# Softmax row sums out of the matmul: feature 0 as a column of ones in a two-layer graph network on eight cores

**Profile.** How to read it: one execution, slowest core, us unless ns; L and a number is a source line. 1 busy time by engine, 2 the same in 40 slices (tenths; PEclk the granted TensorE clock), 3 DMA queues, 4 the chain that set the end, 5 groups by cost and what they waited for, 6 DMA issues and landing times.

```text
span 593.8 us, 6725 instructions; the slowest of 8 cores (585.3 to 593.8 us)
## 1 busy us (share of the span) xinstructions
PE 515.7 (87%) x2282; PEld 421.3 (71%) x2282; DVE 472.5 (80%) x613; ACT 328.9 (55%) x443; POOL 329.0 (55%) x243
## 2 busy tenths in 40 slices
PE   4269898887989899979999999998998698969894
PEld 3246676776878687858888888886886486857673
DVE  3137999896989999896686475699899989798955
ACT  3556736655665846635545663465744474737611
POOL 0114999899999966555237020353355636557581
PEclk9678898899999999989999999999898899989998
DMA  7999997999999999956893977951514433220000
GB/s 224 222 298 329 291 318 186 297 317 309 255 287 321 319 283 288 285 190 208 274 309 151 330 284 230 323 173 71 214 33 179 116 141 110 103 72 1 0 1 36
DMA packets 30098, 124.37 MB, mean 209 GB/s; under 512 B 3824, under 2 KB 5104, under 8 KB 24432
## 3 DMA queue, kind: packets, MB, share of 16 engines
q1 hardware_dynamic: 30064, 123.95, 66.0%
HBM read 123.41 MB, written 0.52 MB: 209 GB/s over the span
## 4 chain that ended last, share of the span: by engine, by line
POOLq 31%; PE 23%; issue 15%; DVE 14%; POOL 6%; DMA 6%; DVEq 2%; ACT 2%; SPq 0%; ACTq 0%
PE bank_l L482 13%; POOLq L957 12%; POOLq L959 12%; PE bank_a L482 7%; DVE part_lo L585 5%; POOLq L997 5%; DMA pieces<-in_rows 4%; DVE product L649 3%; POOL deg_left L972 2%; DMA raw<-in_blocks 2%; DVE nodes L639 2%; DVE agg L599 2%; POOL dinv L964 2%; PE bank_e L510 1%; POOLq L999 1%
## 5 line engine op out<-in xcount | busy, mean ns | idle before, releaser
L585 DVE TENSOR_TENSOR part_lo<-raw,part_hi 128x1024 fp32r<-128x1024 f32 (+1 forms) x104 | 185.9, 1788 | 54.7 <-ACT part_hi L832 54.2
L832 ACT ACTIVATE part_hi<-raw 128x1024 fp32r<-128x1024 f32 (+1 forms) x104 | 143.6, 1387 | 122.6 <-POOL raw L942 39.1
L955 POOL TENSOR_TENSOR deg_left<-deg_left,raw 128x512 f32<-128x512 f32 (+1 forms) x100 | 177.3, 1773 | 20.6 <-DMA raw<-in_blocks 6.7
L482 PE MATMUL bank_l<-part_hi,sta_hi 128*128 128x512 f32 x288 | 119.4, 415 | 31.8 <-ACT sta_hi L839 11.7
L482 PE MATMUL bank_a<-part_hi,sta_hi 128*128 128x512 f32 x272 | 111.5, 410 | 27.6 <-DVE agg L599 12.8
L482 PE MATMUL bank_l<-part_lo,sta_hi 128*128 128x512 f32 x288 | 116.3, 405 | 0.0
L482 PE MATMUL bank_l<-part_hi,sta_lo 128*128 128x512 f32 x288 | 116.1, 404 | 0.0
L482 PE MATMUL bank_a<-part_hi,sta_lo 128*128 128x512 f32 x272 | 109.6, 403 | 0.0
L482 PE MATMUL bank_a<-part_lo,sta_hi 128*128 128x512 f32 x272 | 109.1, 401 | 0.0
L817 ACT ACTIVATE pieces<-pieces 128x1024 f32<-128x1024 f32 (+3 forms) x80 | 77.7, 971 | 31.7 <-DMA pieces<-in_rows 30.9
L482 PEld LDWEIGHTS bank_l<-part_hi,sta_hi 128*128 128x128 f32 x288 | 56.7, 197 | 47.6 <-DVE part_lo L585 20.6
(11 more groups left out here) (108 smaller groups left out, 641.9 us busy)
## 6 DMA issues: line engine op xcount, KB each, us to landing
pieces<-in_rows SPq DMA_DIRECT2D x66, 512.0 KB, 9.8
raw<-in_blocks SPq DMA_DIRECT2D x64, 512.0 KB, 10.0
raw<-in_blocks SPq DMA_DIRECT2D x32, 1024.0 KB, 7.3
raw<-in_own SPq DMA_DIRECT2D x8, 1024.0 KB, 5.0
pieces<-in_rows SPq DMA_DIRECT2D x8, 256.0 KB, 10.6
nodes<-in_xt SPq DMA_DIRECT2D x4, 512.0 KB, 9.6
nodes<-in_x SPq DMA_DIRECT2D x2, 1024.0 KB, 9.4
nodes<-in_x SPq DMA_DIRECT2D x1, 2048.0 KB, 15.2
```

The costliest lines, as they stand in the source:

```text
L482: ins = pe.matmul(banks[h][:], sta[:, s, h * P:(h + 1) * P], mov[:, cols], start=first and n == 0, stop=last and n == len(order) - 1)
L585: dve.tensor_tensor(part(part_lo, u), source(u), part(part_hi, u).bitcast(F32), ALU.subtract).then_inc(lo_ready, 1)
L832: act.activation(part(part_hi, u), source(u), ACT.Copy).then_inc(hi_ready, 1)
L955: ins = pool.tensor_tensor(to, p, q, ALU.add)
```

**Starting point.**

| what | before |
|---|---|
| median of 3 runs | 595.36 us (594.54 to 595.71) |
| the profiled execution's span, slowest core | 593.8 us |
| busy: TensorE, VectorE, ScalarE, GpSimd | 515.7, 472.5, 328.9, 329.0 us |
| TensorE busy in 400 to 572 us of the span | 147.6 us of 172 us |
| VectorE, GpSimd busy in the same stretch | 161.4, 95.6 us |
| GpSimd additions to `e_sum` (L995), 430.8 to 575.3 us | 58.8 us in 31 |
| row-sum matmuls (L446), inside the last unit | 0.94 us |

**Reference program.**

```python
deg = jnp.sum(adj, axis=1); dinv = (deg + 1.0) ** (-0.5)
aug = dinv[:, None] * (adj + jnp.eye(n)) * dinv[None, :]
x = layernorm(x + relu(aug @ x @ weight))                    # layer 0
type_sum = adj @ x
attn_a = sigmoid(concat([type_sum, x]) @ Wa.T + ba)          # gates; attn_b the same with Wb
h = x @ W_sa
scores = (h @ a_left)[:, None] + (h @ a_right)[None, :]
e = where(adj != 0, exp(-leaky_relu(scores, 0.01)), 0.0)
x_a = e / (sum(e, axis=1) + 1e-05) @ h
x_b = adj @ (x @ W_gcnb) + b_gcnb
x = layernorm(x + sigmoid(attn_a * x_a + attn_b * x_b))      # layer 1
```

**Change tried.** After the normalisation, feature 0 of each row is overwritten by 1.0. As a row's features add up to 0, `x @ w` equals the sum over features 1 to 255 with row 0 of the weight subtracted from every row; so row 0 is subtracted from the score rows and gate rows (VectorE) and from `wgc` and `wsa` (GpSimd, after `own_half`), where it becomes zero. Row 0 of what the E units add up is then the sum of `e`; four matmuls with the first unit column turn it into a column. `own_first` keeps the true feature 0 of the core's own rows for the last residual. `e_rows` and its semaphore go. The coefficients (`own_coef`) are now worked out after the last unit.

```diff
             def own_outputs():
-                pe.wait_ge(late_in, 16 * len(late))
+                pe.wait_ge(weights_ready, 1)
...
             def own_row_sums():
-                pe.wait_ge(esum_done, CHUNKS)
-                for r in range(RT):
-                    ins = pe.matmul(bank_a[1][:, r:r + 1], e_sum[:, r * P:(r + 1) * P], ones[:, 0:1], start=True, stop=True)
+                pe.wait_ge(first_kept, 1)
+                pe.wait_ge(mix_taken, 1)
+                for r in range(RT):
+                    ins = pe.matmul(bank_l[0][:, r:r + 1], own_e[:, 0, r * P:(r + 1) * P], eye_sb[:, 0:1], start=True, stop=True)
                 ins.then_inc(row_sums, 1)
...
-                    if u is UNITS[-1]:
-                        (own_outputs, own_row_sums)[h]()
+                    if u is UNITS[-1] and h == 0:
+                        own_outputs()
...
-            pe.wait_ge(coef_ready, 1)
-            pe.wait_ge(first_kept, 1)
+            own_row_sums()
             for r in range(RT - 1):
                 own_scores(r, 0)
...
             def x1_rows(c):
                 dve.wait_ge(root_done, c + 1)
                 for r in range(RT):
-                    ins = normalise(nodes[:, RT * c + r, :], r)
-                ins.then_inc(x1_ready, 1)
+                    normalise(nodes[:, RT * c + r, :], r)
+                dve.drain()
+                if c == 0:
+                    dve.tensor_copy(own_first[:], nodes[:, 0:RT, 0:1])
+                    dve.drain()
+                dve.memset(nodes[:, RT * c:RT * c + RT, 0:1], 1.0).then_inc(x1_ready, 1)
...
-                    dve.tensor_copy(score_rows[:, 0:2, :], bank_t[1][:].rearrange("p (s d) -> p s d", s=2))
+                    sides = bank_t[1][:].rearrange("p (s d) -> p s d", s=2)
+                    dve.tensor_copy(row_first[:], sides[:, :, 0:1])
+                    dve.drain()
+                    for s in range(2):
+                        dve.tensor_scalar(score_rows[:, s, :], sides[:, s, :], row_first[:, s, :], None, ALU.subtract)
...
+            def own_coef():
+                dve.wait_ge(floor_ready, 1)
+                dve.wait_ge(row_sums, 1)
+                dve.scalar_tensor_tensor(out=coef[:], in0=floor[:], scalar=EPS, in1=bank_l[0][:, 0:RT],
+                                         op0=ALU.mult, op1=ALU.add)
+                dve.drain()
                 dve.reciprocal(coef[:], coef[:])
...
+                if q == OWN_DOTS:
+                    dve.wait_ge(gates_in, 32)
+                    dve.tensor_copy(row_first[:], gate_rows[:, :, 0:1])
+                    dve.drain()
+                    for g in range(2):
+                        dve.tensor_scalar(gate_rows[:, g, :], gate_rows[:, g, :], row_first[:, g, :], None, ALU.subtract)
+                    dve.drain()
...
             dve.tensor_copy(own_e[:, 1, :], bank_e[1][:]).then_inc(own_kept_e, 1)
+            own_coef()
...
-                    act.wait_ge(esum_done, c - 1)
...
-            def e_rows(c):
-                pool.wait_ge(masked, c + 1)
-                for r in range(RT):
-                    e = ex[:, c % 2, r * CHUNK:(r + 1) * CHUNK]
-                    if c == 0 and r == 0:
-                        ins = pool.tensor_copy(e_sum, e)
-                    else:
-                        ins = pool.tensor_tensor(e_sum, e_sum, e, ALU.add)
-                    if r < RT - 1:
-                        pool.drain()
-                ins.then_inc(esum_done, 1)
-                pool.drain()
...
-                for c in range(CHUNKS):
-                    if E_ROWS[c] == q:
-                        e_rows(c)
                 if q == OWN_HALF:
                     pool.wait_ge(x1_ready, 1)
                     pool.wait_ge(turned, CHUNKS - 1)
-                    pool.tensor_scalar(own_half, nodes[:, 0:RT, :], 0.5, None, ALU.add).then_inc(half_added, 1)
+                    pool.tensor_scalar(own_half, nodes[:, 0:RT, :], 0.5, None, ALU.add)
+                    pool.drain()
+                    pool.tensor_scalar(own_half[:, :, 0:1], own_first[:], 0.5, None, ALU.add).then_inc(half_added, 1)
+                    pool.wait_ge(late_in, 16 * len(late))
+                    pool.tensor_tensor(wgc, wgc, first_gc.unsqueeze(1).broadcast_to((P, H, D + 2)), ALU.subtract)
+                    pool.tensor_tensor(wsa, wsa, first_sa.unsqueeze(1).broadcast_to((P, H, D)), ALU.subtract).then_inc(weights_ready, 1)
```

More of the change, by code:

```diff
@@ L197 @@
 MASK = [9, 13, 15, 19, 23, 24, 28, 29]
-E_ROWS = [12, 13, 16, 19, 21, 21, 26, 26]
 OWN_DOTS = 17
@@ L251, in two_layers @@
         left_row = deg_left[:, 2, :]
-        e_sum = deg_left[:, 3, :]
+        first_gc = deg_left[:, 3, 0:D + 2]
         left_diag = deg_left[:, 4, :]
         gate_rows = deg_left[:, 5, :].rearrange("p (s d) -> p s d", s=2)
+        first_sa = deg_left[:, 6, 0:D]
         own_a, own_e = agg[:, 0], agg[:, 1]
@@ L286, in two_layers @@
         floor = sb("floor", [P, RT])
+        own_first = sb("own_first", [P, RT, 1])
+        row_first = sb("row_first", [P, 2, 1])
         logit = sb("logit", [P, RT, 2])
@@ L318, in two_layers @@
         bent = sem("bent")
-        ex_ready, masked, esum_done = sem("ex_ready"), sem("masked"), sem("esum_done")
+        ex_ready, masked = sem("ex_ready"), sem("masked")
         floor_ready = sem("floor_ready")
         own_kept_a, first_kept, own_kept_e = sem("own_kept_a"), sem("first_kept"), sem("own_kept_e")
+        mix_taken = sem("mix_taken")
         out_a, out_e = sem("out_a"), sem("out_e")
         logits_ready, gates_ready, mix_ready, squash_done = sem("logits_ready"), sem("gates_ready"), sem("mix_ready"), sem("squash_done")
-        row_sums, coef_ready, half_added, out_norm = sem("row_sums"), sem("coef_ready"), sem("half_added"), sem("out_norm")
+        weights_ready = sem("weights_ready")
+        row_sums, half_added, out_norm = sem("row_sums"), sem("half_added"), sem("out_norm")
         consts = [(a_sb[:], a_cols), (wsat, w_sat),
                   (bias_ab[:], b_ab.partition_broadcast(P))]
-        late = [(wgc[:, :, 0:D], w_gc), (wgc[:, :, D:D + 2], w_sum), (bias_row, b_gc.partition_broadcast(P)), (wsa, w_sa)]
+        late = [(wgc[:, :, 0:D], w_gc), (wgc[:, :, D:D + 2], w_sum), (bias_row, b_gc.partition_broadcast(P)), (wsa, w_sa),
+                (first_gc[:, 0:D], w_gc[0, 0, :].partition_broadcast(P)), (first_gc[:, D:D + 2], w_sum[0, 0, :].partition_broadcast(P)),
+                (first_sa, w_sa[0, 0, :].partition_broadcast(P))]
         def raw_block(u):
@@ L725, in own_gates @@
                     dve.tensor_tensor(mix[:, r, :], (bank_l + bank_t)[r][:, 0:D], bias_row, ALU.add)
[L726 to L729, removed]
                 dve.wait_ge(gates_ready, 1)
@@ L732, in own_gates @@
                 dve.drain()
+                for r in range(RT):
+                    ins = dve.tensor_scalar(mix[:, r, :], mix[:, r, :], gate[:, r, 1:2], None, ALU.mult)
+                ins.then_inc(mix_taken, 1)
+            def own_coef():
[4 more added lines that the diff above has]
+                dve.drain()
                 dve.reciprocal(coef[:], coef[:])
-                for r in range(RT):
-                    dve.tensor_scalar(mix[:, r, :], mix[:, r, :], gate[:, r, 1:2], None, ALU.mult)
                 dve.drain()
@@ L755, in _ @@
                         mask(c)
+                if q == OWN_DOTS:
[5 more added lines that the diff above has]
+                    dve.drain()
                 if q in range(OWN_DOTS, OWN_DOTS + RT):
                     r = q - OWN_DOTS
-                    dve.wait_ge(gates_in, 32)
                     for g in range(2):
```

**Predicted.** The prediction took TensorE to set the last phase's pace, standing still about 22 us, mostly waiting for VectorE. Waits won less added costs, 13 - 2.5 = 10.5 us, gave 584.9 us, range 579 to 590.5.

**Outcome.** The kernel now needs 2.8% less time.

The changed kernel takes 578.12 us (median of 4 runs, 576.86 to 579.30) against 594.95 us before: a ratio of 0.9718, 95% interval 0.9701 to 0.9735.

The account below looks back on a forecast made before the run.

Parts of the forecast that it names:

- VectorE's loss: Last phase: normalisations, dot products, part_lo and mask operations slowed beside GpSimd's e_sum additions, together about 25 us.
- Only what TensorE now waits for is won: Last phase: of the 22 us TensorE stands still, removing the additions wins 13 us; other waits have other causes.
- The added parts: Costs set against the gain: drains and memsets 1 us, coefficients at most 0.5 us, moved GpSimd work 1 us; 2.5 us.
- The largest piece: Last chunk's normalisation: own_half and two weight subtractions on GpSimd move up there and may stretch VectorE, 1 us.
- The row sums: Their matmuls move from inside the last unit to behind it and cost the same there.
- The rival: Three GpSimd operations hold the last chunk 6 us, TensorE's waits elsewhere do not shrink: 600 us; chance of slower 0.05.

**Why the prediction was too small.**

**The main cause of the gain: GpSimd's additions to `e_sum` slowed VectorE, and TensorE waited for VectorE.** The kernel before with the additions left out took 573.06 us instead of 594.63 us. The changed kernel with the additions put back, their sum used by nobody, took 601.9 us. With each of the 32 put back as a tiny power of 128x4 elements, it took 578.9 us, no different from the changed kernel's 578.1 us, though GpSimd was kept 57.6 us against 62.7 us. So neither GpSimd's time nor its order of work counted, only what the additions did to VectorE: four normalisations took 5.67 us beside four additions and 1.38 us beside four powers. This part of the prediction held; it had put VectorE's loss at about 25 us, and leaving out the additions cut VectorE's busy time from 472.5 to 451.2 us, by 21.3 us.

The Trainium skill, page "SBUF — State Buffer", section "Who interferes with whom", says that VectorE shares one pair of SBUF ports with GpSimd: an operation of VectorE in a two-port mode and a GpSimd operation exclude each other, and whichever issues first keeps the pair for the whole instruction; an operation of VectorE with two inputs from SBUF contends with a GpSimd operation that reads SBUF. The trace agrees for the additions, as the 5.67 us show. It does not for the powers: there four normalisations ran in 1.38 us from 0.07 us after the first of four powers had begun, so VectorE was not held for the whole of it. The measurement decides here: the additions held VectorE and the powers did not. Whether that is their size or their kind was not tried.

**The step that failed: "Only what TensorE now waits for is won", put at 13 us.** This step took 13 of the 22 us that TensorE stood still as the whole prize of removing the additions. They were worth 594.63 - 573.06 = 21.6 us. On the slowest cores the waits shrank as sized: TensorE's idle time from 400 us to the end of the last unit is 22.2 us in the kernel before and 8.9 us without its additions, 13.3 us less. But there TensorE's busy time for the same matmuls fell by another 9.7 us, from 159.8 to 150.1 us, and for this the sum had no term. It goes with the granted clock, which in that stretch is 0.94 to 0.96 on the eight cores of the kernel before and 0.99 to 1.00 without the additions. The windows of the kernel before had shown it: 0.85 to 0.94 in five of its six stretches of 25 us between 400 and 550 us.

That 13 us of waits came out on the slowest core was in part luck. By the medians of the eight cores the idle time fell by 16.4 us, from 21.3 to 4.9 us, and the busy time by 6.6 us; so the waits, too, were put too low. Nor are all of the 9.7 us the additions' doing: behind a wait of 2.08 us that lies before the first addition, the slowest core took 7.37 us for a unit which the kernel without the additions ran in 5.75 us behind the same wait. What makes the clock fall behind one such wait and not behind the next stays open.

**The added parts were put at 2.5 us and cost 5.1 us** (578.12 us against 573.06 us for the old form without its additions). The largest piece was named, but put at 1 us. GpSimd's two subtractions of row 0 from the weights run beside the last chunk's dot products, two of which took 1.37 and 1.31 us instead of 0.43 us. Without the two subtractions the kernel took 576.66 us, and a ratio to the kernel before of 0.9677 instead of 0.9718: 1.5 to 2.4 us for 2.7 us of GpSimd. `own_half` moved up as well, to the last chunk's normalisation, which takes 2.98 us instead of 1.39 us. It moved as far in the old form without its additions, which took 573.06 us, so it is no part of the 5.1 us. The row sums cost the same in their new place, as forecast: from the end of the last unit to the end of the program every core takes 12.4 instead of 11.5 us, and 0.94 us of matmuls are gone from the last unit. A chunk's drain and memset take 0.17 us of VectorE (0.30 instead of 0.13 us from a normalisation to the next dot product), 1.4 us for eight chunks if none of it is hidden. What is left, about 3 us with the drains and memsets in it, was not run part by part and stays open.

**The rival did not come.** A last chunk held by three GpSimd operations, without any gain elsewhere, would have ended at 600 us. The last chunk was held, but the waits elsewhere did shrink, as their cause was the additions.

Set beside the forecast, 13 - 2.5 = 10.5 us, the runs give 21.6 - 5.1 = 16.5 us. This is the difference of the two kernels' medians again (594.63 - 578.12), and no check of its own; the first set of runs, with 594.95 us before, gave 16.8 us.

**What to carry to other kernels.**

Where TensorE waits for another engine again and again, read its granted clock and the length of a unit behind a wait beside one without, and do so on every core. Here, removing the additions took 13.3 us of waits and 9.7 us of busy time from the slowest core, and 16.4 and 6.6 us by the medians of the eight. An engine off the critical path can cost most by what its operations do to VectorE's beside them; before counting its time as free, compare the same VectorE operation with and without it. And work moved off one place lands somewhere: put it where VectorE has no operation of the sensitive kind to run.

**What the runs showed of the hardware.**

- The same wait did not always cost the same. A wait of 2.08 us was followed by a unit of 7.37 us in the kernel before, and in the same place by one of 5.75 us in the kernel before without its additions. In the changed kernel a wait of 2.5 us was followed by units of 5.70 to 5.73 us on five cores and of 7.18 to 7.34 us on three, against 5.44 us without a wait.
- A small GpSimd operation takes longer beside VectorE's work, but need not hold VectorE. The power of 128x4 elements took 1.04 us alone and 57.6 / 32 = 1.8 us on average beside VectorE's work, gaps included, while VectorE's normalisation next to it stayed at 1.38 us.
- The costs did not simply add. The added parts cost 5.1 us with the additions gone, and 601.89 - 594.63 = 7.3 us with the additions there, the last of which stood in another order.
